# Softmax denominators and quotients of an attention stage read directly from PSUM

## The diff under test

The two copies of banks 4 and 5 to SBUF are dropped. The reciprocal reads bank 5 and the quotient reads bank 4; they follow one another at the place of the copies. The semaphore of the copies is gone: TensorE's next writes into banks 4 and 5, and GpSimd's normalisation of the next sequence, wait for the quotient. For the last step the reciprocal and the quotient come at the end of the attention instead of after tile 3 of the stage behind it.

```diff
-        def dve_drain(v, seq, n):
+        def dve_y(v, seq, n):
+            p, s = step_pair(n), step_stripe(n)
             v.wait_ge(av_m.sem, av_m.at((seq, n, 31)))
 ...
-            c4, c5, _ = cbuf(n)
-            v.tensor_copy(out=c4, in_=bank(4))
-            v.tensor_copy(out=c5, in_=bank(5)).then_inc(drn.sem, drn.up((seq, n)))
-
-        def dve_recip(v, seq, n):
-            v.wait_ge(drn.sem, drn.at((seq, n)))
-            c5 = cbuf(n)[1]
-            v.reciprocal(out=c5, in_=c5).then_inc(rcp.sem, rcp.up((seq, n)))
-
-        def dve_y(v, seq, n):
-            p, s = step_pair(n), step_stripe(n)
-            c4, c5, _ = cbuf(n)
+            v.reciprocal(out=rbuf(n), in_=bank(5)).then_inc(rcp.sem, rcp.up((seq, n)))
             v.wait_ge(rcp.sem, rcp.at((seq, n)))
-            v.tensor_tensor(out=qy(p, ALLR, s * 512, (s + 1) * 512), in0=c4, in1=c5,
-                            op=ALU.mult).then_inc(y_done.sem, y_done.up((seq, n)))
+            v.tensor_tensor(out=qy(p, ALLR, s * 512, (s + 1) * 512), in0=bank(4), in1=rbuf(n), op=ALU.mult).then_inc(
+                y_done.sem, y_done.up((seq, n)))
 ...
                 if n:
                     if steps[n - 1]:
                         dve_unit(v, seq, sindex[seq][(n - 1, 1)])
-                    dve_drain(v, seq, n - 1)
+                    dve_y(v, seq, n - 1)
                     if steps[n] and steps[n][0][0] not in "kq":
                         dve_unit(v, seq, sindex[seq][(n, 0)])
-                    dve_recip(v, seq, n - 1)
                 if steps[n] and steps[n][0][0] in "kq":
                     dve_unit(v, seq, sindex[seq][(n, 0)])
-                if n:
-                    dve_y(v, seq, n - 1)
 ...
             dve_unit(v, seq, sindex[seq][(NSTEP - 1, 1)])
-            dve_drain(v, seq, NSTEP - 1)
+            dve_y(v, seq, NSTEP - 1)
 ...
-                if i == 3:
-                    dve_recip(v, seq, NSTEP - 1)
-                    dve_y(v, seq, NSTEP - 1)
 ... (TensorE, first value product of step n; the same in GpSimd and before the first product of the next stage)
                 if n:
-                    t.wait_ge(drn.sem, drn.at((seq, n - 1)))
+                    t.wait_ge(y_done.sem, y_done.at((seq, n - 1)))
```

More of the change, by code:

```diff
@@ L230, in build_nc, with rbuf @@
         C4 = D[:, 0:512]
[L231 to L238, removed]
+        def rbuf(n):
+            return R2f[:, 2048:2560] if n == NSTEP - 1 else C4
         cosT = R7[:, 0:2048]
@@ L302, in build_nc @@
         r_mul = sig("rope_first_products")
-        drn = sig("values_copied")
         rcp = sig("values_recip")
@@ L636, in pool_a @@
                     if seq == 0 and n1_step[i] + 1 == n:
-                        g.wait_ge(drn.sem, drn.at((0, n - 1)))
+                        g.wait_ge(y_done.sem, y_done.at((0, n - 1)))
                         pool_first_norm(g, i)
@@ L1608, in pe_f @@
                         t.wait_ge(am_ld[seq].sem, am_ld[seq].at((0, 7) if seq else 0))
-                        t.wait_ge(drn.sem, drn.at((seq, NSTEP - 1)))
+                        t.wait_ge(y_done.sem, y_done.at((seq, NSTEP - 1)))
                     else:
```

## What the kernel has to compute

```python
def _L0_attn_a_ref(x, w_q, w_k, w_v, w_o):
    ...
    q = _apply_rope(q, cos, sin)
    k = _apply_rope(k, cos, sin)
    att = jnp.einsum('bqhd,bkhd->bhqk', q, k) / jnp.sqrt(jnp.asarray(HD, x.dtype))
    att = jax.nn.softmax(att, axis=-1)
    y = jnp.einsum('bhqk,bkhd->bqhd', att, v).reshape(b, s, H * HD)
    return y @ w_o.T

x = x + _L0_attn_a_ref(_layernorm(x, axis=-1), ...)
x = x + _L0_ffn_ref(_layernorm(x, axis=-1), ...)
x = x + _L0_attn_b_ref(_layernorm(x, axis=-1), ...)
x = x + _L0_ffn_ref(_layernorm(x, axis=-1), ...)
```

## The kernel as it stood

| | |
|---|---|
| median of 3 executions | 2332.6 us (2326.88 to 2572.44) |
| profiled execution | 2327.07 us, span of its slowest core 2325.5 us |
| spans of the 8 cores | 2310.3 to 2325.5 us |
| mean granted TensorE clock | 0.982 to 0.988 of full speed |
| busy: TensorE (PE) | 2168.3 us, 93% |
| busy: ScalarE (ACT) | 1416.4 us, 61% |
| busy: VectorE (DVE) | 1079.3 us, 46% |
| exponentials of attention a | 1024 of 1023 ns |
| reciprocals, 128x512 | 62 and 2, of 3350 ns |
| copies of banks 4 and 5 | 64 of each, 691 and 680 ns |

### One profiled run, no edit

How to read it: one execution, slowest core, us unless ns; L and a number is a source line. 1 busy time by engine, 2 the same in 40 slices (tenths; PEclk the granted TensorE clock), 3 DMA queues, 4 the chain that set the end, 5 groups by cost and what they waited for, 6 DMA issues and landing times.

```text
span 2325.5 us, 64844 instructions; the slowest of 8 cores (2310.3 to 2325.5 us)
## 1 busy us (share of the span) xinstructions
PE 2168.3 (93%) x25336; PEld 1177.4 (51%) x25336; DVE 1079.3 (46%) x1632; ACT 1416.4 (61%) x1808; POOL 714.1 (31%) x588
## 2 busy tenths in 40 slices
PE   2899999999889999999997999999999799999998
PEld 1466665665444444444444666666555344444443
DVE  5555555654336542433433455555433653343353
ACT  4499998998744443223211999999998554332321
POOL 2555555563212211311226222222210221132122
PEclk9999999999999999999998999999999999999999
DMA  9510113336537640211285111110235673022122
GB/s 226 115 26 19 34 28 78 88 87 143 137 94 189 194 120 31 73 46 46 59 168 116 21 21 28 21 28 12 77 86 185 171 181 116 1 73 68 28 86 82
DMA packets 199143, 197.74 MB, mean 85 GB/s; under 512 B 146753, under 2 KB 156481, under 8 KB 198594
## 3 DMA queue, kind: packets, MB, share of 16 engines
q1 hardware_dynamic: 184786, 159.51, 25.4%
q0 software_dynamic: 13584, 33.57, 8.3%
q10 hardware_dynamic: 480, 0.53, 0.1%
HBM read 128.80 MB, written 50.07 MB: 77 GB/s over the span
## 4 chain that ended last, share of the span: by engine, by line
PE 81%; DVE 5%; issue 3%; DMA 3%; ACT 3%; SPq 3%; POOL 2%; ACTq 0%; DVEq 0%; POOLq 0%
PE ps L396 81%; ACT R L1029 2%; SPq L945 1%; DMA D<-D 1%; DMA R<-x 1%; POOL R L514 1%; SPq L736 1%; DVE nst_b L415 1%; DVE nst_b L416 1%; DMA vpscr<-R 0%; DVE R L1354 0%; DMA sm<-sm 0%; DVE R L1293 0%; POOL R L578 0%; ACT R L1060 0%
## 5 line engine op out<-in xcount | busy, mean ns | idle before, releaser
L396 PE MATMUL ps<-R 64*64 64x512 bf16 (+2 forms) x15456 | 1558.0, 379 | 52.9 <-ACT R L1029 9.7
L1029 ACT ACTIVATE R<-ps 128x1024 bf16<-128x1024 f32 x1024 | 1004.0, 1023 | 145.5 <-PE ps L396 128.2
L396 PEld LDWEIGHTS ps<-R 64*64 64x64 bf16 (+2 forms) x15456 | 732.5, 105 | 697.7 <-issue 213.6
L396 PE MATMUL ps<-R,WQK 64*64 64x512 bf16 (+1 forms) x4032 | 375.2, 386 | 21.9 <-DVE R L1200 12.3
L396 PE MATMUL ps<-WVO,R 64*64 64x256 bf16 (+3 forms) x4368 | 298.5, 298 | 53.2 <-DMA R<-R 46.2
L514 POOL TENSOR_TENSOR R<-R 128x512 bf16<-128x512 f32 x128 | 180.8, 1432 | 451.3 <-DVE R L1163 451.3
L427 ACT ACTIVATE nst_m<-nst_m,sm 128x1 f32<-128x1 f32 x128 | 37.3, 292 | 394.9 <-DVE nst_m L421 394.7
L396 PEld LDWEIGHTS ps<-WVO,R 64*64 64x64 bf16 (+1 forms) x4368 | 180.0, 106 | 155.7 <-issue 74.0
L396 PE MATMUL ps<-R,D 128*128 128x512 bf16 x1024 | 237.0, 385 | 23.0 <-DMA D<-D 13.7
L396 PEld LDWEIGHTS ps<-R,WQK 64*64 64x64 bf16 (+1 forms) x4032 | 162.4, 108 | 128.4 <-issue 38.1
L1215 DVE RECIPROCAL D<-D 128x512 f32<-128x512 f32 x62 | 207.7, 3350 | 5.1
(11 more groups left out here) (111 smaller groups left out, 1287.1 us busy)
## 6 DMA issues: line engine op xcount, KB each, us to landing
R<-x SPq DMA_DIRECT2D x54, 512.0 KB, 5.1
xscr<-R SPq DMA_DIRECT2D x32, 512.0 KB, 3.0
R<-xscr SPq DMA_DIRECT2D x24, 512.0 KB, 4.4
out<-R SPq DMA_DIRECT2D x24, 512.0 KB, 3.4
R<-R SPq DMA_DIRECT2D x256, 32.0 KB, 2.0
WQK<-x SPq DMA_DIRECT2D x10, 512.0 KB, 3.8
x1scr<-WQK SPq DMA_DIRECT2D x10, 512.0 KB, 4.8
R<-x1scr SPq DMA_DIRECT2D x10, 512.0 KB, 4.7
```

What stands on the lines that cost most here:

```text
L396: return t.matmul(out, lhsT, rhs, start=start, stop=stop, skip_group_check=True, **kw)
L1029: sc.activation(out=P(n * 16 + kt), in_=PS[kt % 2][:, :], func=AF.Exp, scale=0.125).then_inc(ex.sem, ex.up((seq, n, kt)))
```

## Forecast, written ahead of the run

TensorE and ScalarE, both nearly full in the first attention, were taken as the bound: 2332.6 us before, plus 2.2 us for each of 62 steps (136 us), plus 2 us for the last steps, about 2470 us; range 2435 to 2498 us.

## Timing with the edit

The kernel now needs 9.3% more time.

The changed kernel takes 2544.07 us (median of 4, 2537.16 to 2554.24) against 2329.74 us before: a ratio of 1.0927, with a 95% interval from 1.0898 to 1.0956. That is 214 us slower, outside the predicted range of 2435 to 2498 us. In some executions the cores of one die ran at a lower clock and took longer; the ratios and the times of the changed kernels leave these out, while the medians of the kernel before include them.

The account below looks back on a forecast made before the run.

Parts of the forecast that it names:

- That the hold moves from the copies to the quotient, and makes a wait of 2.4 to 2.6 us in each step: Banks 4 and 5 in attention: freed by the quotient near 410.8 to 411.0 us, so TensorE stands 2.4 to 2.6 us.
- The forecast's own terms: End of the quotient on VectorE: 406.54 + 3.35 + about 0.1 + 0.7 to 0.9, written as 410.8 to 411.0 us.
- The way out that the prediction named: TensorE reaches the first value product later or regains the stall from its gaps: about 2345 us; within 2%, chance 0.04.
- That a step loses 2.2 us, 136 us over 62 steps, because neither TensorE nor ScalarE can catch up: Attention steps: only 0.2 to 0.4 us of small gaps reclaimable per step, so 2.2 us lost in each, 136 us.
- The term of the sum that failed: Attention steps: 2.2 us lost in each of 62 steps, 136 us.
- That nothing comes back from the dropped copies: VectorE: the 1.37 us of copies saved per step return nothing, as VectorE waits for TensorE and isn't the bound.
- The small terms: Last steps, with no such value product behind them: a later eviction costs some 2 us.
- The rivals: VectorE: direct PSUM reads or the new order cost time by themselves; raised with the experiments, no chance given.

## Review

### Why the prediction was wrong

The direction was right and the size too small: 136 us were forecast for the steps and 138 in all, 214 us were measured. The main cause of the measured outcome is that banks 4 and 5, the PSUM buffers of the value products and their row sums, stay occupied through a reciprocal of 3.36 us. TensorE, which works in order, waits for them 138.1 us in 60 steps. And nearly every wait of over 2 us comes with a stretch behind it in which TensorE is granted half its clock (47 of 49 on the slowest core, where the half clock is there at the restart or comes up to 1.1 us after it), worth about 70 us more.

**That the hold moves from the copies to the quotient, and makes a wait of 2.4 to 2.6 us in each step: right.** The trace of the changed kernel has 2.42 us in the step looked at and 138.1 us in all, 2.3 us each; 11 steps, most of them late in a sequence, have 1.0 to 1.7 us only. (The forecast's own terms add up to 410.7 to 410.9 us for the end of the quotient, 0.1 us less than it wrote; a shift that small changes nothing.) The way out that the prediction named, that TensorE wins the wait back from its own gaps, didn't open. With the copies alone put back the kernel took 2352 us. With the reciprocal cut to a quarter of its columns, so that the banks come free before TensorE wants them in nearly every step, its time was 1.0007 times that of before.

**That a step loses 2.2 us, 136 us over 62 steps, because neither TensorE nor ScalarE can catch up: close for the waits alone, in part by luck.** With eleven surplus score tiles put into each wait, which leave the wait for the banks and take away the idleness, the kernel took 2474 us. That is 141 us over the kernel before, and close to the 2470 us of the prediction. But a full step there lost more than 2.2 us: 19.00 us in the one looked at against 16.34 before, 2.66 us, of which ScalarE's idle time was 2.39 us where 2 had been forecast. Steps late in each sequence lost less, which brings the mean down to 2.3 us. The mean was met, its make-up not.

**The term of the sum that failed is the 2.2 us that a step was to lose in all.** It stopped at the wait, took the matmuls behind it at their old speed, and so put the clock at nothing. In the trace they aren't at that speed: in the step looked at the granted clock is 1.00 in the 2.4 us of idleness, and 0.52 in the 2.8 us from a little over 1 us after TensorE restarts, while it is busy throughout. The next three exponentials, which need a score tile each, then start 0.56, 0.68 and 0.40 us late. This step of 16.34 us became one of 20.83 us, and the mean step of the two sequences lost 3.4 us, where 2.2 us more were expected. In the stretch from 400 to 530 us the clock fell from 1.00 to 0.92, over the whole run from about 0.985 to 0.954. The price is shown by the filled wait: more matmuls, the clock back at 0.985 to 0.987, and 2474 instead of 2544 us. The mean clocks of the two runs give a like figure, as an estimate: 5.0% of 2541.5 us is 127 us of full-speed work that wasn't granted, against 1.5% of 2473.0 us, 37 us, with the waits filled. Of these 90 us 70 show in the time. Two levels of the clock, set by how busy TensorE has been, are what the Trainium skill describes in "TensorE: Matmul & The Clock Gate", in Part 1, "The HAM clock gate" (1.2 and 2.4 GHz). The trace agrees, with 1.00 in the 2.5 us of another wait and 0.50 in the 2.5 us stretch behind it, and with 1.00 behind a filled wait.

**That nothing comes back from the dropped copies: right.** VectorE is 86 us less busy (1079.3 to 993.5 us), and with the reciprocal cut to 128 columns, with this relief and only 2.9 us of waits, the kernel isn't measurably faster: 0.9973 to 1.0041 times the time of before.

**The small terms.** Only 2 us were put down to the new order on VectorE. With the copies back and the order kept, the kernel was 18 us slower than before: evictions of filler tiles stand behind copies, reciprocal and quotient (24.3 us of waits for one line of them, 13.9 us before), and a load of weights came late (6.1 us; why isn't shown). How much of these 18 us is also in the 214 us wasn't isolated. In the changed kernel those evictions cost 12.8 us of waits, no more than before, so the two don't simply add; probably TensorE comes late enough there anyway. The split of 214 us into about 141 for the hold and 70 for the clock comes from one run, of which two executions count, and its difference.

The rivals fall by the same numbers, as causes of a loss of this size. A cost of reading PSUM directly would have stayed with the reciprocal of 128 columns, where none is seen, and a loss from the order alone would have stayed with the copies back, where 18 us of 214 did.

### What to carry to other kernels

A copy out of a bank isn't waste when it is shorter than the work that follows: here 1.3 us of copies gave TensorE its banks 2.9 us earlier (1.28 us after VectorE starts on them instead of 4.15), and VectorE had the time. Before a producer's buffer is held through a slow operation, count in the timeline how long the producer has other work before it wants the buffer back, and compare the two. When a new wait on TensorE of some 2 us recurs in every step, price it at more than its length, and look at the clock in short windows at the end of the wait and behind it; the mean over the span all but hides it.

### What the runs showed of the hardware that wasn't expected

- An idle stretch of 2.4 us of TensorE within otherwise full work was followed by half the clock (0.50 to 0.52 in stretches of 2.5 to 3.0 us), step after step. One of 0.76 us wasn't (1.00 in the 4.7 us behind it), nor were 8 of the 11 of 1.0 to 1.7 us (1.00 over a stretch of 66 us with three of them).
- The drop doesn't come at a fixed point. In the step at 406 us TensorE restarted at full clock and lost it about 1 us into its new work; in those at 535 and 1419 us it restarted at half. So a profile can show slow matmuls a little way behind the wait that goes with them.
- More TensorE work made the kernel faster: 2728 matmuls more on a core (62 steps of 44), 70 us less.
- The reciprocal takes 3358 ns for 512 columns from PSUM and 3350 ns from SBUF, 1.76 us for 256 columns and 0.96 us for 128; it goes with the columns, not with the place of its source.
- The quotient took 692 ns in each step with its first operand in PSUM, and 691 to 1222 ns (840 on average) with both in SBUF. Why is not shown.
